# Routing of the second experts spread over attention slots, the experts moved from group 1 to group 5

## What was changed

Only the second layer moves. (1) Routing on VectorE is cut into pieces, a piece a slot, from slot 0 of group 0 to slot 6 of group 1; ScalarE no longer waits for its end ahead of the prologue, and the two counting matmuls take a pair of PSUM banks in the common order at slot 6 of group 0. The routing buffers no longer overlap the buffer of probabilities. (2) The scatter is issued a tile (two DMAs) a slot, from slot 7 of group 1 on, so 4, 11, 11 and 6 tiles in groups 1 to 4. (3) The weights' rounds move from group 0 to the odd slots of groups 2 and 3. (4) The experts run between groups 4 and 5. (5) The gathers and sums of two tiles a group become four tiles a group in groups 10 to 15. (6) The latents of (group 1, half 1) and (group 2, half 0) are split by GpSimd like the later ones; attention output of sequence 0 goes to a buffer of its own, since the rows to be scattered are still needed; a memset of the shift rows waits for the projection; and ScalarE's last loop is unrolled.

```diff
+        MOE_AT = 5
+        ROUND_AT = [(2 + r // 4, 1 + 2 * (r % 4)) for r in range(ROUNDS)]
...
-            return use[0] == "latent" and use[1:] > (2, 0)
+            return use[0] == "latent" and use[1:] > (1, 0)
...
# ScalarE, ahead of the prologue
-            act.wait_ge(const1, CONSTANTS)
             act.wait_ge(L[1]["ev_dve"], NT)
-            act.wait_ge(L[1]["routed"], 1)
...
# VectorE, in slot x of group q
-                    if q == 0 and 1 <= x <= ROUNDS:
-                        round_lo_dve(dve, 1, x - 1)
+                    if (q, x - 1) in ROUND_AT:
+                        round_lo_dve(dve, 1, ROUND_AT.index((q, x - 1)))
                     for use in small_uses(q, x):
                         small(use)
+                    route_piece(q, x)
...
+                if (q, x) == (0, 7):
+                    route.scan(1)
+                    route.scan(2)
...
# GpSimd
+                    if (1, 7) <= (q, x) and scattered < NT:
+                        scatter_pool(pool, 1, scattered, scattered + 1)
+                        scattered += 1
+                    if (q, x) in GATHERS:
+                        n = GATHERS[q, x]
                         gather_pool(pool, 1, n, n + 2)
...
# TensorE
-                if q == 1:
-                    values(0, NS - 1)
...
+                if q == MOE_AT:
+                    values(q - 1, NS - 1)
...
                     moe_pe(pe, 1)
...
# program order on VectorE (TensorE and ScalarE alike)
             proj_dve(dve, 1)
-            route_dve(dve, 1)
             attention1_dve(dve)
```

More of the change, by code:

```diff
@@ L198, in two_layers, with y_rows @@
         lt_hi, lt_lo, shift_rows = [t.rearrange("p (k c m t) -> p k c m t", k=2, c=2, m=2) for t in (lt_hi, lt_lo, shift_rows)]
-        start = at[0]
+        prob1 = carve(2 * HG * 512).rearrange("p (k h t) -> p k h t", k=2, h=HG)
+        after_prob1 = at[0]
         routing.append(routing_buffers())
-        at[0] = start
+        at[0] = after_prob1
         stats = [rt[0].rearrange("p n e -> p (n e)")[:, 0:NT * 6].rearrange("p (n c) -> p n c", c=6)
                  for rt, _ in routing]
-        prob1 = carve(2 * HG * 512).rearrange("p (k h t) -> p k h t", k=2, h=HG)
         experts.append(experts_buffers(1, len(CH1)))
         oT = carve(SEQ)
-        y1 = XN
+        y_first = carve(TB * D).rearrange("p (n d) -> p n d", n=TB)
+        def y_rows(b):
+            return y_first if b == 0 else XN[:, b * TB:(b + 1) * TB, :]
         wq = sb("wq", [P, 3 * D + NE])
@@ L334, in zero_slots, with scatter_pool @@
                            zeros.unsqueeze(1).to_broadcast([P, NTABLE // 4, 8 * D])).then_inc(zeroed[l], 16)
-        def route_pool(pool, l):
+        def scatter_pool(pool, l, first, end):
             s = L[l]
[L338 to L341, removed]
+            if first == 0:
+                pool.wait_ge(s["routed"], 1)
+                pool.wait_ge(s["xn_rest"], NT)
+                pool.wait_ge(zeroed[l], 16)
+            for n in range(first, end):
                 for c in range(2):
@@ L402, in route_pe @@
             chosen = routing[l][0][4][:].rearrange("p n e -> p (n e)")
-            pe.matmul(PS[:, 6, 0:NT * NE], before[:], chosen, start=True, stop=True)
-            pe.matmul(PS[:, 7, 0:NT * NE], ones[:], chosen, start=True, stop=True).then_inc(s["route_pe"], 1)
+            mm = pe.matmul(PS[:, bank, 0:NT * NE], before[:], chosen, start=True, stop=True)
+            if l == 1:
+                mm.then_inc(aux_full, 1)
+            pe.matmul(PS[:, bank + 1, 0:NT * NE], ones[:], chosen, start=True, stop=True).then_inc(s["route_pe"], 1)
         def attention0_pe(pe, first, end):
@@ L779, in proj_dve, with __init__, link, wide @@
                 latent_rest(NT - 1, 1)
[L781 to L791, removed]
+        class Route:
+            def __init__(self, dve, l):
+                self.dve, self.l, self.s, self.count = dve, l, L[l], 0
+            def link(self, ins):
+                self.count += 1
+                ins.then_inc(self.s["route"], 1)
+                self.dve.wait_ge(self.s["route"], self.count)
+            def wide(self, t):
@@ L792, in wide, with over_tiles @@
                 return t[:].unsqueeze(2).to_broadcast([P, NT, NE])
-            def over_tiles(t):
+            def over_tiles(self, t):
                 return t[:].unsqueeze(1).to_broadcast([P, NT, NE])
[L796 to L803, removed]
@@ L812, in route_dve @@
[L812 to L818, removed]
@@ L835, in route_dve, with below_top @@
-            while shift < NT:
+            def below_top(self):
+                dve, l, s, link = self.dve, self.l, self.s, self.link
+                (rel, ex, tmp, hot1, chosen, hot2), r_map = routing[l]
+                top, first, second, e2, z, tot = r_small
+                dve.wait_ge(s["ev_dve"], NT)
+                dve.wait_ge(loaded_w0, 16 * 5)
+                logits = v_lg[:, :, D:D + NE] if l == 0 else lg1[:]
+                if l == 0:
+                    link(dve.tensor_tensor(tmp[:], logits, self.over_tiles(gb), ALU.add))
+                    logits = tmp[:]
+                link(dve.tensor_reduce(top[:], logits, AX.X, ALU.max))
+                dve.tensor_tensor(rel[:], logits, self.wide(top), ALU.subtract).then_inc(s["route_act"], 1)
@@ new lines, in first_choice, with first_hot @@
+            def first_choice(self):
+                dve, l, s, link = self.dve, self.l, self.s, self.link
+                (rel, ex, tmp, hot1, chosen, hot2), r_map = routing[l]
+                top, first, second, e2, z, tot = r_small
+                dve.wait_ge(s["route_act"], 1)
+                link(dve.tensor_scalar(tmp[:], rel[:], 0.0, None, ALU.is_ge))
+                link(dve.tensor_tensor(tmp[:], tmp[:], self.over_tiles(iota_e), ALU.mult))
+            def first_hot(self):
+                dve, l, s, link = self.dve, self.l, self.s, self.link
+                (rel, ex, tmp, hot1, chosen, hot2), r_map = routing[l]
+                top, first, second, e2, z, tot = r_small
+                dve.wait_ge(s["route_act"], 2)
+                link(dve.tensor_reduce(z[:], ex[:], AX.X, ALU.add))
+                link(dve.tensor_reduce(first[:], tmp[:], AX.X, ALU.min))
+                link(dve.tensor_tensor(hot1[:], self.over_tiles(iota_e), self.wide(first), ALU.is_equal))
+                link(dve.scalar_tensor_tensor(out=ex[:].rearrange("p n e -> p (n e)"),
+                                              in0=hot1[:].rearrange("p n e -> p (n e)"), scalar=-BIG,
+                                              in1=rel[:].rearrange("p n e -> p (n e)"), op0=ALU.mult, op1=ALU.add))
@@ new lines, in second_choice @@
+            def second_choice(self):
+                dve, l, s, link = self.dve, self.l, self.s, self.link
+                (rel, ex, tmp, hot1, chosen, hot2), r_map = routing[l]
+                top, first, second, e2, z, tot = r_small
+                dve.tensor_reduce(second[:], ex[:], AX.X, ALU.max).then_inc(s["route_act"], 1)
+                dve.wait_ge(s["route_act"], 3)
+                link(dve.tensor_tensor(tmp[:], ex[:], self.wide(second), ALU.is_equal))
+                link(dve.tensor_tensor(tmp[:], tmp[:], self.over_tiles(iota_e), ALU.mult))
@@ new lines, in second_hot @@
+            def second_hot(self):
+                dve, l, s, link = self.dve, self.l, self.s, self.link
+                (rel, ex, tmp, hot1, chosen, hot2), r_map = routing[l]
+                top, first, second, e2, z, tot = r_small
+                link(dve.tensor_reduce(first[:], tmp[:], AX.X, ALU.min))
+                link(dve.tensor_tensor(hot2[:], self.over_tiles(iota_e), self.wide(first), ALU.is_equal))
+                dve.tensor_tensor(chosen[:], hot1[:], hot2[:], ALU.add).then_inc(s["route_pe"], 1)
@@ new lines, in sum_of_two, with two_weights @@
+            def sum_of_two(self):
+                dve, l, s, link = self.dve, self.l, self.s, self.link
+                top, first, second, e2, z, tot = r_small
+                dve.wait_ge(s["route_act"], 4)
+                link(dve.reciprocal(z[:], z[:]))
+                link(dve.tensor_tensor(e2[:], e2[:], z[:], ALU.mult))
+                link(dve.scalar_tensor_tensor(out=tot[:], in0=z[:], scalar=1e-20, in1=e2[:], op0=ALU.add, op1=ALU.add))
+            def two_weights(self):
+                dve, l, s, link = self.dve, self.l, self.s, self.link
+                top, first, second, e2, z, tot = r_small
+                link(dve.reciprocal(tot[:], tot[:]))
+                link(dve.tensor_tensor(w_top[l][0][:], z[:], tot[:], ALU.mult))
+                link(dve.tensor_tensor(w_top[l][1][:], e2[:], tot[:], ALU.mult))
@@ new lines, in counted, with scan @@
+            def counted(self, totals):
+                dve, l, s, link = self.dve, self.l, self.s, self.link
+                rel = routing[l][0][0]
+                dve.wait_ge(s["route_pe"], 2)
+                link(dve.tensor_copy(rel[:].rearrange("p n e -> p (n e)"), totals))
```

(177 more changed lines are left out.)

90 lines of the change are left out of this document (26 added, 64 removed).

## The program it belongs to

```python
x = L0_attn_x
xn = _layernorm(x)
x = x + _L0_attn_ref(xn, ...) + _L0_ffn_ref(xn, ...)
xn = _layernorm(x)
x = x + _L1_attn_ref(xn, ...) + _L1_ffn_ref(xn, ...)

# _L1_attn_ref: 16 heads of rank 64, causal, 8 columns of v a head
lt = jnp.einsum('btr,hrs->bhts', latent, head_mats)
att = softmax(causal(jnp.einsum('bhts,bus->bhtu', lt, latent) / sqrt(R)))
y = (att @ v) @ o_w.T + o_b
# _L1_ffn_ref
w, idx = jax.lax.top_k(softmax(xt @ Wg.T), 2)
w = w / (w.sum(axis=-1, keepdims=True) + 1e-20)
h = silu(einsum('td,ehd->teh', xt, W1)) * einsum('td,ehd->teh', xt, W3)
y = einsum('te,ted->td', cw, einsum('teh,edh->ted', h, W2))
```

## Where the time went without the edit

| | us |
|---|---|
| median of 3 runs (lowest to highest) | 1337.0 (1334.82 to 1337.15) |
| profiled execution, its own time | 1329.8 |
| its span in the profile | 1328.0 |
| TensorE matmul busy | 1150.4 (87%) |
| VectorE busy | 863.1 (65%) |
| ScalarE busy | 697.7 (53%) |
| GpSimd busy | 424.5 (32%) |

### Profiler output for the unedited kernel

How to read it: one execution, slowest core, us unless ns; L and a number is a source line. 1 busy time by engine, 2 the same in 40 slices (tenths; PEclk the granted TensorE clock), 3 DMA queues, 4 the chain that set the end, 5 groups by cost and what they waited for, 6 DMA issues and landing times.

```text
span 1328.0 us, 33332 instructions
## 1 busy us (share of the span) xinstructions
PE 1150.4 (87%) x11723; PEld 688.9 (52%) x11724; DVE 863.1 (65%) x1681; ACT 697.7 (53%) x1247; POOL 424.5 (32%) x397
## 2 busy tenths in 40 slices
PE   4767799999895645759999999999999999999997
PEld 4545667777564422327677544444444444444445
DVE  6755568777474887736666566666666667666643
ACT  4545466666443430635555565555555555555554
POOL 1067644444377107740000032221233332321320
PEclk9889999999899865979999999999999999999999
DMA  8613112111111101422222000000000000000002
GB/s 275 262 63 119 50 54 57 55 55 48 34 52 49 47 0 52 123 61 61 60 63 61 23 11 10 10 6 6 11 10 10 10 11 10 9 3 11 12 24 64
DMA packets 66259, 64.80 MB, mean 49 GB/s; under 512 B 11984, under 2 KB 57624, under 8 KB 66032
## 3 DMA queue, kind: packets, MB, share of 16 engines
q1 hardware_dynamic: 55632, 37.16, 9.5%
q0 software_dynamic: 10528, 26.23, 6.0%
HBM read 33.86 MB, written 29.23 MB: 48 GB/s over the span
## 4 chain that ended last, share of the span: by engine, by line
PE 66%; POOL 11%; issue 9%; DVE 8%; ACT 3%; DMA 2%; DVEq 1%; SPq 0%; ACTq 0%; POOLq 0%
PE PS L1232 19%; PE PS L1256 10%; PE PS L507 10%; POOL slots_in L343 10%; PE PS L1196 5%; PE PS L530 4%; PE PS L518 4%; PE PS L532 2%; ACT arena L1361 2%; PE PS L1238 1%; PE PS L1203 1%; PE PS L495 1%; DVE maxima L1438 1%; PE PS L1267 1%; POOL arena L361 1%
## 5 line engine op out<-in xcount | busy, mean ns | idle before, releaser
L1438 DVE TENSOR_REDUCE maxima<-PS 128x2 f32<-128x1024 f32 (+1 forms) x256 | 295.2, 1158 | 171.2 <-PE PS L1203 105.9
L1361 ACT ACTIVATE arena<-PS 128x1024 f32<-128x1024 f32 x256 | 261.4, 1023 | 239.1 <-PE PS L1232 120.9
L1232 PE MATMUL PS<-arena 64*128 64x512 f16 (+3 forms) x2304 | 254.5, 327 | 16.3 <-ACT arena L1361 10.8
L1533 POOL CAST arena<-arena 128x1024 f16<-128x1024 f32 x27 | 28.0, 1037 | 508.5 <-ACT arena L1349 508.5
L343 POOL DMA_INDIRECT slots_in<-XN,slot x128 | 132.8, 1038 | 146.2 <-DVE slot L867 100.3
L1232 PEld LDWEIGHTS PS<-arena 64*128 64x128 f16 x2304 | 87.8, 95 | 160.4 <-issue 89.0
L507 PE MATMUL PS<-weights,xeT 128*128 x852 | 164.2, 330 | 4.1 <-ACT xeT L655 0.6
L1256 PE MATMUL PS<-arena 128*32 128x512 f32 (+3 forms) x1536 | 157.5, 497 | 1.2 <-ACT arena L1361 0.9
L1196 PE MATMUL PS<-arena 64*128 64x512 f16 (+3 forms) x768 | 125.8, 338 | 26.6 <-DVE arena L1428 15.6
L1232 PE MATMUL PS<-arena,shift_unit 64*128 64x512 f16 (+3 forms) x768 | 126.0, 325 | 0.0
L530 PE MATMUL PS<-weights,arena 103*128 (+1 forms) x497 | 98.5, 274 | 7.3 <-DVE ye L961 4.9
(11 more groups left out here) (180 smaller groups left out, 2011.9 us busy)
## 6 DMA issues: line engine op xcount, KB each, us to landing
slots_in<-gat POOLq DMA_DIRECT2D x2, 4608.0 KB, 21.7
xe<-slots_in SPq DMA_DIRECT2D x142, 64.0 KB, 1.8
slots_out<-ye SPq DMA_DIRECT2D x142, 64.0 KB, 1.5
arena<-in_w_in SPq DMA_DIRECT2D x4, 816.0 KB
arena<-in_b_in SPq DMA_DIRECT2D x1, 3264.0 KB, 18.0
arena<-in_w SPq DMA_DIRECT2D x4, 704.0 KB, 4.4
X<-in_x SPq DMA_DIRECT2D x4, 512.0 KB, 6.8
slots_in<-XN,slot POOLq DMA_INDIRECT x128, 2.2
```

The costliest lines, as they stand in the source:

```text
L1232: mm = pe.matmul(PS[:, first + half, at_col:at_col + width], left[rows, keys] if t < 3 else left[rows, :], right[rows, q % 2, c, m, querie ...
L1361: act.activation(prob1[:, x % 2, 2 * n:2 * n + 2, :], banks, ACT.Exp, scale=RANK ** -0.5).then_inc(exp1_done, 1)
L1438: dve.tensor_reduce(maxima1[:, q % 2, :, m, column], banks[:, :, 0:width], AX.X, ALU.max).then_inc(aux_free, 1)
```

## Timing with the edit

New time over old: 0.973, so faster.

| | before | after |
|---|---|---|
| median of the runs, us | 1335.91 (4 runs) | 1298.99 (4 runs, 1298.07 to 1301.87) |
| ratio to before, 95% interval | | 0.973 (0.9709 to 0.975) |
| profiled execution, its span, us | 1329.8, 1328.0 | 1299.15, 1297.4 |
| TensorE matmul busy, us | 1150.4 | 1147.4 |
| VectorE / ScalarE / GpSimd busy, us | 863.1 / 697.7 / 424.5 | 857.9 / 698.0 / 434.6 |

The account below looks back on a forecast made before the run. Later groups were taken as bound by TensorE (36.98 of 38 us busy), with about 13 us of VectorE free in each. 20 (prologue) + 14.5 (wait) + 2.5 (clock) - 5 (stalls) = 32 us, so 1305 us, between 1295 and 1318.

Parts of the forecast that it names:

- the one named first: Ahead of the second layer's prologue: routing fills VectorE for about 21 us with almost nothing else running; moving it gains 20 us.
- The prologue can start some 20 us earlier and is no shorter: Prologue behind the routing: starts some 20 us earlier once routing leaves the path; VectorE's maxima keep its length.
- The routing fits into VectorE's free time in the groups at 1 to 2 us a group: Groups 0 to 3: lumps of routing and rounds stall TensorE 1 to 2 us a group, about 5 with scatter traffic.
- The forecast's way to the slower side: Groups 2 to 4: GpSimd's late latent splits cost over 1 us for some 33 slots, plus routing in groups 0, 1; about 1342 us.
- The wait of 14.5 us for the first expert rows goes whole: After group 0, before the experts: TensorE's 14.5 us wait goes whole, the scatter being over in group 4.
- the cold start: First experts: TensorE starts at a granted clock of 0.50, costing 2 to 3 us; most should go, 2.5 in the sum.
- Group 0 gains nothing: Group 0: about 13 us of routing replace the weights' rounds, VectorE stays close to full, so no gain.

## Looking back

### Why the prediction came true, and where it did not

The forecast was 1305 us out of 1337, 32 us less, and the kernel took 1298.99 instead of 1335.91, 36.9 us less. The main cause is the one named first: **the routing of the second layer left the path.** Put back in one piece ahead of the prologue, with all else as changed, it made the kernel 1315.89 us where the changed one took 1299.62 on the same chip: 16.3 of 36.3 us. Of the rest, the later place of the experts gave 11.5 us by itself: with the routing and the weights' rounds put back and only that place changed, the kernel took 1319.91 us beside 1331.41. (A group is one sequence with four heads, in ten slots; the rounds split the experts' weights in two.)

- *The prologue can start some 20 us earlier and is no shorter.* Right. From the last projection matmul to the first scores the traces show 54.58 us before and 34.30 after. The prologue itself keeps 32 us (482.07 to 514.07, before 496.86 to 529.16), and VectorE's maxima set it: VectorE was busy for 24.43 us of it both times, 20.8 of them with maxima, which after the change waited only 1.4 us for TensorE.
- *The routing fits into VectorE's free time in the groups at 1 to 2 us a group, and with the scatter's traffic and the weights' rounds all this costs about 5 us.* Right in its sum, not in its spread: the four groups that carry it are 3.2, 1.1, 0.7 and 0.0 us longer than later ones, 5.0 together. With the routing taken out of them 1.6 us are left, so 21 us of routing cost 3.4 us of TensorE's time; with the rounds put back in group 0, groups 2 and 3 lost 1.7 of their excess. The scatter costs nothing there: three groups with neither routing nor rounds had the common 37.6 us while the scatter ran. The forecast's way to the slower side, GpSimd's late splits of the latents, did not come about. The time named for it, 1342 us, does not follow from its terms either: 33 us for the slots alone bring 1305 to 1338, and as much again to 1371.
- *The wait of 14.5 us for the first expert rows goes whole, and most of the cold start with it, because the scatter is over in group 4 before the experts begin.* This is the step that failed. Slots were counted as 11 a group, and they are 10: the last three tiles of the scatter stand behind GpSimd's split of a latent in slot 6 of group 4, the last DMA is issued at 707.65 us, and TensorE still waits 4.39 us. The cold start stayed almost whole: in the first 5 us of the experts the granted clock was 0.50, the lower of its two levels, after the wait of 14.51 us and also after that of 4.39, and from the first expert tile to the last it took 148.57 us instead of 149.17. So of the 14.5 us 10.1 came, of the 2.5 us put on the clock at most 0.6 (the traces with the same wait range from 148.1 to 149.1), and 1.5 us more in the slots behind the experts, for which no run shows a cause: 12.3 us together, not 17 (10.2 to 12.9 in the six traces with this scatter). With the last scatter 11 us earlier, ahead of that split, the wait was gone, the clock in the first 5 us was 0.66, and the experts with the four slots behind them took 3.3 to 3.8 us less again, though the whole kernel's time could not be told from the changed one's.
- *Group 0 gains nothing, since the routing takes the room that the weights' rounds leave.* Too low: the forecast weighed VectorE's time alone and put the rounds' other cost at nothing. VectorE was busy for 35.09 of the 46.27 us of group 0 before, but ScalarE waited there for the loads of the weights, 6.3 us in three waits, and the scores' exponentials and TensorE behind it. The longest of them, before the change:

```profile
546.26 1.38 ACT L311 ACTIVATE weights<-arena 128x1408 f16<-128x1408 f32 x1 [3.90 <-DMA arena<-in_w]
547.54 1.92 ACT L1361 ACTIVATE arena<-PS 128x1024 f32<-128x1024 f32 x2
548.61 0.39 PE L1196 MATMUL PS<-arena 64*128 64x512 f16 x2 [3.40 <-ACT arena L1361]
```

The first slots of group 0 became 4.6 us shorter and the last six slots ahead of the experts 3.7 us, 8.3 us that the forecast did not count; what the routing's pieces cost in the same group is within the 5.0 us above. With the rounds put back in group 0, the routing ahead of the prologue and the scatter still gone, 6.2 of the 8.3 us came back; the other 2.1 stay open. With the rounds put back in group 0 beside the routing the kernel took 1306.85 us, at a ratio of 0.9801 instead of 0.973, and the groups that the rounds touch were 7.0 us longer in all.

The two misses, 4.7 us too much for the wait (17 against 12.3) and 8.3 us too little for group 0, pull against each other: 32 - 4.7 + 8.3 is 35.6 us, within 0.2 of what the two traces show. That the forecast came out near the time is in part luck: two wrong terms of opposite sign.

The terms do not simply add. With the routing ahead of the prologue the rounds in group 0 cost 4.6 us in the groups that they touch, what groups 2 and 3 gain by it taken off; with the routing in group 0 they cost 7.0 us. There VectorE was busy for 29.87 of the 32.19 us of the last six slots of group 0, against 22.94 of 28.21 with the rounds alone. That both want VectorE in the same slots fits this; no run separates it from ScalarE's waits for the loads, which were 7.1 us against 6.3.

### What to carry to other kernels

A chain of small dependent instructions that holds every engine is worth cutting into pieces when a later stage is bound by another engine: here 21 us of VectorE's time cost 3.4 us once they lay in slots that TensorE bounds. When work is spread one piece a slot towards a deadline, count the slots from the trace, look at what the issuing engine has to do ahead of the last piece, and leave the last transfer's landing before the deadline; a scatter whose last tiles stood behind one late split still made the next stage wait 4.39 us. A wait made shorter need not give back the clock: 4.39 us left it at 0.50 as 14.51 us had. And look at what else leaves a full stage: the rounds of weights, a side matter in the diff, were worth 4.6 to 7.0 us.

### What the runs showed of the hardware

A VectorE tensor_scalar of 128x256 in f32, SBUF to SBUF, took 0.29 us by itself and 3.14 us when it started 0.5 us into a GpSimd memset of 3.52 us; it ended 0.14 us after the memset. A second run with the same overlap gave 3.15 us. A tensor_tensor with the same output size, started during the same memset, took its usual 0.43 us. So the tensor_scalar stood until the memset had ended, and the tensor_tensor did not. The Trainium skill has a rule for this in "SBUF — State Buffer", section "Who interferes with whom": a VectorE instruction in a two-port mode and a GpSimd instruction exclude each other for a whole instruction, tensor_scalar can be such a one, and a tensor_tensor with both inputs in SBUF is held by a GpSimd instruction that reads SBUF, not by one that only writes it. The trace agrees with both halves (3.14 us against 0.29, and 0.43 us unchanged); that the tensor_scalar ran in a two-port mode is not seen in it.
